# Two transformer layers with modulation: low-rank FFN weights summed inside setup, first elements' normed input made a phase earlier, and a new order of slots in the last phase

**Profiler page.** The page is one execution under the profiler, slowest core; times in us unless marked ns, Lnnn a source line. Parts: engine busy times, 40 slices in busy tenths (PEclk is TensorE's granted clock), DMA queues, the critical chain, the costliest instruction groups (busy, mean ns, idle before and its releaser), DMA issues. The chain is left out here.

```text
span 2126.5 us, 50311 instructions
## 1 busy us (share of the span) xinstructions
PE 1886.9 (89%) x16538; PEld 1526.7 (72%) x16538; DVE 1404.7 (66%) x4197; ACT 1066.2 (50%) x2001; POOL 539.0 (25%) x802
## 2 busy tenths in 40 slices
PE   5799999999999999949799999996988988988985
PEld 4567667676766676637789999994777777777774
DVE  4678778787877787725456666664666666666662
ACT  1366566566656665524433333333565565655642
POOL 2322222222322232210001111212223323233232
PEclk9899999999999999979999999997999999999996
DMA  2444444444444444249721111101211101001000
GB/s 101 86 86 97 92 93 96 89 96 93 96 89 94 93 96 84 54 102 200 179 78 40 58 41 39 39 31 38 86 34 56 42 32 64 32 32 64 23 34 33
DMA packets 76532, 154.87 MB, mean 73 GB/s; under 512 B 18829, under 2 KB 30566, under 8 KB 76134
## 3 DMA queue, kind: packets, MB, share of 16 engines
q1 hardware_dynamic: 74342, 152.63, 29.8%
q10 hardware_dynamic: 2048, 0.53, 0.1%
HBM read 77.00 MB, written 25.23 MB: 48 GB/s over the span
## 5 line engine op out<-in xcount | busy, mean ns | idle before, releaser
L582 DVE CUSTOM_DVE_ANT_0 soft_nat<-soft_nat,soft_neg_mask 128x512 f32<-128x512 f32 (+3 forms) x1024 | 478.9, 516 | 145.5 <-PE soft_nat L655 131.4
L509 ACT ACTIVATE soft_pT<-soft_st 128x512 f32<-128x512 f32 x640 | 375.2, 598 | 322.5 <-PE soft_st L670 320.6
L487 POOL TENSOR_SCALAR_AFFINE_SELECT soft_pT<-soft_pT 128x256 f32<-128x256 f32 (+1 forms) x384 | 177.2, 483 | 614.1 <-ACT soft_pT L509 574.6
L670 PE MATMUL soft_st<-soft_pack 97*128 97x512 f32 (+3 forms) x1024 | 291.8, 347 | 27.5 <-DMA soft_pack<-soft_mrow 25.3
L655 PE MATMUL soft_nat<-soft_pack 96*128 96x512 f32 (+3 forms) x1024 | 283.2, 338 | 14.2 <-DVE soft_mcol L582 7.6
L655 PEld LDWEIGHTS soft_nat<-soft_pack 96*128 96x128 f32 x1024 | 176.6, 194 | 60.3 <-issue 27.3
L670 PEld LDWEIGHTS soft_st<-soft_pack 97*128 97x128 f32 x1024 | 167.0, 192 | 51.5 <-DMA soft_pack<-soft_mrow 44.8
L1684 ACT ACTIVATE ffn_g<-ffn_up 128x512 f32<-128x512 f32 x128 | 76.7, 599 | 221.8 <-PE ffn_up L1731 220.9
L684 PE MATMUL soft_pv<-soft_pT,soft_vaug 128*32 128x512 f32 (+3 forms) x2048 | 167.8, 446 | 1.5 <-ACT soft_oT L524 1.5
L956 POOL TENSOR_SCALAR_AFFINE_SELECT lin_pT<-lin_pT 128x512 f32<-128x512 f32 x128 | 78.6, 635 | 304.8 <-ACT lin_pT L982 304.8
L1744 PE MATMUL ffn_down<-ffn_w_hi,ffn_g_lo 128*128 128x256 f32 x512 | 144.9, 283 | 0.0
(11 more groups left out here) (230 smaller groups left out, 4311.3 us busy)
## 6 DMA issues: line engine op xcount, KB each, us to landing
soft_pack<-soft_split SPq DMA_DIRECT2D x768, 64.0 KB, 2.4
soft_ln_x<-in_x SPq DMA_DIRECT2D x16, 512.0 KB, 3.6
soft_xres<-in_x SPq DMA_DIRECT2D x16, 512.0 KB, 3.9
x_after<-soft_xres SPq DMA_DIRECT2D x16, 512.0 KB, 2.7
comp_raw<-in_b SPq DMA_DIRECT2D x32, 256.0 KB, 5.2
comp_raw<-in_a SPq DMA_DIRECT2D x32, 256.0 KB, 5.0
ffn_x<-x_after SPq DMA_DIRECT2D x16, 512.0 KB, 4.0
x_after<-ffn_x SPq DMA_DIRECT2D x16, 512.0 KB, 2.9
```

The source lines that it names most:

```text
L487: e.affine_select(out=part, in_=part, pattern=[[0, part.shape[1]], [1, P]], compare_op=ALU.is_ge, fill=0.0, base=0, channel_multiplier=-1) ...
L509: e.activation(dst, bank[:], ACT.Exp, scale=float(HD) ** -0.5).then_inc(s[f"exp{i}_done"], 1)
L582: mm = e.tensor_tensor_reduce(bank[:, at:at + keys], bank[:, at:at + keys], neg_mask[:, S - keys:S], 1.0, LOWEST, ALU.add, ALU.max, cols[: ...
L670: mm = e.matmul(bank[:, at:at + S - P * t], pack[0:rows, 1, hd, P * t:P * t + P], pack[0:rows, 0, hd, P * t:S], start=True, stop=True, ski ...
```

**Timings so far.**

| | us |
|---|---|
| median of 3 runs | 2124.82 |
| lowest and highest | 2123.64, 2127.17 |
| the profiled execution | 2128.23 |
| its span in the trace | 2126.5 |
| TensorE busy | 1886.9 (89%) |
| VectorE busy | 1404.7 (66%) |
| ScalarE busy | 1066.2 (50%) |
| GpSimd busy | 539.0 (25%) |
| SyncE's first load for softmax behind setup | 40.10 |
| softmax's last store | 928.83 |
| FFN's first load | 1055.67 |
| tail's first load | 1452.69 |

**Computes.**

```python
mod = (silu(c) @ wmod).reshape(16, 6, 1, 256)   # sa, ca, ga, sb, cb, gb
h = layernorm(x) * (1 + ca) + sa
x = x + ga * attention(h)
h = layernorm(x) * (1 + cb) + sb
x = x + gb * ffn(h)
```

```python
W = einsum('k,kir,kro->io', w, A[idx], B[idx])   # A: 64 x d_in x 64, B: 64 x 64 x d_out
```

**Change tried.**

`compose` is gone as a step of its own. Its 32 slots are worked in `setup_phase`, between the modulations: SyncE issues one transfer of 64 partitions by 5 KB per product (the host concatenates A and B), the raw ring stays eight and that of the split parts is four. ScalarE's and VectorE's slots and SyncE's are unrolled; TensorE has 20 slots static and the last 12 in a hardware loop of three. The sums go to memory in float32 (`summed`, two times 1 MB). `ffn_phase` reads them into the tail of `res.x` and splits them in its body -1. Both the softmax phase's and the tail's element 0 have their h made by the phase before (transposes, `modulate`, `split`), and "hT" is skipped in body -1. GpSimd's preparation in softmax is reordered. The tail gets a new `PLAN`, new slots for statistics, roots, `normalise` and the adds, and the last element a second `x2`. `bodies` gets an argument that keeps its default.

```diff
                     if p == 2 and valid(b - 1, n):
+                        if isinstance(b, int) and b == 1:
+                            e.wait_ge(sums_stored, 32)
...
             e.memset(neg_mask[:], 0.0).then_inc(s["ones_set"], 1)
...
             e.memset(mcol[:], 0.0).then_inc(s["ones_set"], 1)
+            e.wait_ge(s["ones_set"], 3)
+            for G in range(2):
+                pads(G)
+            def rest():
+                for G in range(2, 4):
+                    pads(G)
+                for i in range(2):
+                    e.memset(vaug[i][:, :, :, HD:32], 1.0).then_inc(s["ones_set"], 1)
+                    e.wait_ge(s["ones_set"], i + 4)
...
             def body(b, par, half_b):
+                if isinstance(b, int) and b == 0:
+                    rest()
...
+                            if step == "hT" and not (isinstance(bb, int) and bb == 0):
...
                     e.wait_ge(s["v_done"], 2 * (bg + 1))
+                    if isinstance(bg, int) and (bg, G) == (0, 0):
+                        e.wait_ge(s["ones_set"], 5)
...
+    x2 = m.sb("x2", [P, 2, T, D])
...
+    def sum_of(b):
+        return x2[:, 1 if isinstance(b, int) and b == n - 1 else 0]
...
-    PLAN = [(0, "scores", 0, 0, None), (1, "nrm", 3, -1, 0), (1, "qk", 2, 0, 1), (2, "kv", 0, 0, 2), (3, "hT2", 0, -2, 0),
-            (4, "values", 0, 0, None), (5, "hT2", 1, -2, 1), (5, "qk", 3, 0, 2), (6, "aT", 0, -1, 0), (6, "aT", 1, -1, 1),
-            (7, "scores", 1, 0, None), (8, "nrm", 0, 0, 2), (9, "o", 0, -1, 0), (10, "hT", 0, 1, 1), (11, "hT", 1, 1, 2),
-            (11, "out", 0, -2, 0), (12, "out", 1, -2, 1), (13, "values", 1, 0, None), (14, "o", 1, -1, 2),
-            (15, "scores", 2, 0, None), (16, "kn", 1, 0, 0), (16, "nrm", 1, 0, 1), (17, "qk", 0, 1, 2), (18, "kv", 1, 0, 0),
-            (20, "values", 2, 0, None), (23, "scores", 3, 0, None), (24, "nrm", 2, 0, 1), (24, "qk", 1, 1, 2),
-            (25, "v", 0, 1, 0), (27, "values", 3, 0, None), (28, "v", 1, 1, 1), (29, "kn", 0, 1, 2)]
-    STATISTICS = (0, 4, 5, 6)
-    STATISTICS2 = (18, 18, 20, 20)
-    ACT_STEPS = {"scores": (("copy", 1),), "values": (("oT", 2),), "hT": (("hT", 1),), "hT2": (("hT2", 1),), "v": (("v", 2),),
-                 "aT": (("aT", 1),), "kn": (("kn", 1),), "qk": (("ex", 1), ("km", 4))}
+    PLAN = [(0, "scores", 0, 0, None), (1, "nrm", 3, -1, 0), (2, "qk", 2, 0, 1), (2, "kv", 0, 0, 2), (3, "aT", 0, -1, 0),
+            (4, "values", 0, 0, None), (6, "aT", 1, -1, 1), (6, "hT2", 0, -2, 2), (7, "qk", 3, 0, 0), (8, "scores", 1, 0, None),
+            (9, "nrm", 0, 0, 1), (9, "hT2", 1, -2, 2), (10, "o", 0, -1, 0), (11, "values", 1, 0, None), (13, "hT", 0, 1, 1),
+            (13, "hT", 1, 1, 2), (14, "o", 1, -1, 0), (15, "scores", 2, 0, None), (16, "kn", 1, 0, 1), (17, "nrm", 1, 0, 2),
+            (17, "out", 0, -2, 0), (18, "kv", 1, 0, 1), (19, "out", 1, -2, 2), (20, "values", 2, 0, None), (22, "qk", 0, 1, 0),
+            (23, "scores", 3, 0, None), (24, "nrm", 2, 0, 1), (25, "qk", 1, 1, 2), (28, "v", 0, 1, 0),
+            (27, "values", 3, 0, None), (28, "v", 1, 1, 1), (29, "kn", 0, 1, 2)]
+    STATISTICS = (10, 11, 12, 13)
+    STATISTICS2 = (22, 22, 25, 25)
...
-                since(e, s["y_done"], 2 * (b - 1) + i + 1)
-                e.tensor_tensor(x2[:, rows, :], xres[:, rows, :], gated[:, rows, :], ALU.add).then_inc(s["x_done"], 1)
+                if not isinstance(b, int) or b < n - 1:
+                    since(e, s["y_done"], 2 * (b - 1) + i + 1)
+                e.tensor_tensor(sum_of(b)[:, rows, :], xres[:, rows, :], gated[:, rows, :], ALU.add).then_inc(s["x_done"], 1)
...
-                    if slot_ == 11 and valid(b + 2, n):
+                    if slot_ == 15 and valid(b + 2, n):
                         norm.rsqrt(e, b + 2)
-                    if slot_ == 22 and valid(b - 1, n):
...
-                    if slot_ in (14, 16) and valid(b - 2, n):
-                        add2(b - 2, (slot_ - 14) // 2)
-                    if slot_ in (15, 18) and valid(b - 1, n):
-                        i = (slot_ - 15) // 3
+                    if slot_ in (20, 22) and valid(b - 2, n):
+                        add2(b - 2, (slot_ - 20) // 2)
+                    if slot_ in (21, 23) and valid(b - 1, n):
+                        i = (slot_ - 21) // 2
...
-                    if slot_ in (13, 14, 15, 16) and valid(b + 2, n):
-                        norm.normalise(e, b + 2, slot_ - 13)
-                    if slot_ in (23, 24, 25, 26) and valid(b - 1, n):
-                        norm2.normalise(e, b - 1, slot_ - 23)
+                    if slot_ in (18, 19, 20, 21) and valid(b + 2, n):
+                        norm.normalise(e, b + 2, slot_ - 18)
+                    if slot_ in (2, 3, 4, 5) and valid(b - 2, n):
+                        norm2.normalise(e, b - 2, slot_ - 2)
...
+    PAIRS = TOPK // 2
+    SLOTS = 2 * PAIRS
+    RAW, RING = 8, 4
+    WIDTH = (D, F)
+    idx = m.sb("idx", [1, 2, TOPK], U32)
+    wcol = m.sb("wcol", [P, 2, PAIRS])
+    raw = m.sb("raw", [P, RAW, D + F])
+    sums = [m.sb("sum", [P, C * F])[:], late[:].rearrange("p i t d -> p (i t d)")]
+    part = [m.sb(f"ab_{x}", [P, RING, D + F], F32R) for x in ("hi", "lo")]
...
+                e.dma_start(ct[i][:], c_in[i].rearrange("(c p) b -> p c b", p=P)).then_inc(s["c_loaded"], 16)
+            e.dma_start(wm[0][:], wmod_in[0].rearrange("(c p) j -> p c j", p=P)).then_inc(s["wm_loaded0"], 16)
             norm.load(e, 0)
-            weights.load(e, lambda i: stage[:, i])
+            e.wait_ge(s["picked"], 6 * ROUNDS)
+            for first in range(0, SLOTS, RAW):
+                f = first // PAIRS
+                _, chosen = nc.values_load_multi_w_load_instructions(
...
+                for r in range(RAW):
+                    if first:
+                        e.wait_ge(s["split_done"], 2 * (first + r - RAW + 1))
+                    for half in range(2):
+                        e.dma_start(raw[64 * half:64 * half + 64, r, :],
+                                    ab[f, ds(chosen[2 * r + half], 1)].rearrange("o r x -> (o r) x")).then_inc(
+                            s[f"ab_loaded{r}"], 16)
+                if first == 0:
+                    e.dma_start(wm[1][:], wmod_in[1].rearrange("(c p) j -> p c j", p=P)).then_inc(s["wm_loaded1"], 16)
+                if first == RAW:
+                    weights.load(e, lambda i: stage[:, i])
...
+            e.wait_ge(s["summed"], 4)
+            e.dma_start(summed[0], sums[0]).then_inc(sums_stored, 16)
...
+            e.wait_ge(sums_stored, 16)
+            e.wait_ge(s["summed"], 8)
+            e.dma_start(summed[1], sums[1]).then_inc(sums_stored, 16)
...
-            e.wait_ge(s["loaded"], 64)
+            e.wait_ge(s["c_loaded"], 32)
...
+            for slot in range(SLOTS):
+                split_hi(slot)
+                if slot == PAIRS + RING - 1:
+                    sum_up(0)
+                if slot == PAIRS + RING + 1:
+                    e.wait_ge(s["mods_done"], 4)
+                    for c in range(C):
+                        norm.modulate(e, 0, c, acc[0][c])
+            sum_up(1)
...
-            weights.split(e, lambda i: stage[:, i])
-            for i in range(2):
...
+            for slot in range(SLOTS):
+                split_lo(slot)
+                if slot == PAIRS + RING + 3:
+                    for c in range(C):
+                        norm.split(e, 0, c, 0)
+                if slot in (2, 10):
+                    modulation(slot // 8)
+                if 20 <= slot < 28 and slot % 2 == 0:
+                    weights.split_piece(e, lambda i: stage[:, i], slot // 2 - 10)
...
+            def multiply(slot, r, f):
+                wa = WIDTH[f]
+                first = isinstance(slot, int) and slot % PAIRS == 0
+                if first and f == 0:
+                    e.wait_ge(s["spread_done"], 2)
+                if first and f == 1:
+                    e.wait_ge(s["mods_done"], 8)
+                    e.wait_ge(s["guard"], 6)
+                e.wait_ge(s["split_done"], slot * 2 + 2)
...
+            STATIC = PAIRS + RING
+            for slot in range(STATIC):
+                if slot in (0, 8):
+                    modulation(slot // 8)
+                multiply(slot, slot % RING, slot // PAIRS)
+            e.wait_ge(s["summed"], 4)
+            for c in range(C):
+                norm.transpose(e, 0, c, acc[0][c])
+            with e.Fori(0, (SLOTS - STATIC) // RING) as i:
                 for r in range(RING):
+                    multiply(i * RING + (STATIC + r), r, 1)
...
-def compose(nc, m, w_ab, w1, w2, picked):
...
-    RING = 8
-    SLOTS = TOPK // 2
-    ROUNDS = SLOTS // RING
-    WIDTH = ((D, F), (F, D))
...
+    late = res.x[:, n - 4:n].rearrange("p b t d -> p (b t d)")
+    sums = [late[:, f * C * F:(f + 1) * C * F] for f in range(2)]
...
+            for f in range(2):
+                e.dma_start(sums[f], summed[f]).then_inc(s[f"sums_loaded{f}"], 16)
```

(54 more changed lines are left out.)

216 lines of the change are left out of this document (75 added, 141 removed).

**After the run.** Run time went down by 3.6%.

The changed kernel takes 2051.02 us in the median of four runs (2049.12 to 2053.71). Beside it the kernel before had 2125.99, and the ratio is 0.9641, with a 95% interval of 0.961 to 0.9671. The forecast was 2053, and it is met. Its parts are met less well: softmax took 11 us more than the sum had for it, the tail 21 less, and that these two errors nearly cancel is luck. The profiled execution took 2049.12 us with a span of 2047.4, 79.1 less than the span before.

What follows compares the result with a forecast made beforehand. Elements stood idle during setup and the weight sum, and TensorE, held by VectorE's results, set the tail's pace. Terms summed to -72, taking the profiled 2128.2 to 2056, so the median to 2053 us; range 2022 to 2095.

Steps and rivals of the forecast that it cites:

- Setup and the weight sum: Old setup and the weight sum between phases become one longer setup of 130.9 us in place of 163.1: -32.2.
- Softmax start: Start of softmax: h is ready, so projection and first scores come earlier behind setup's end: -7.5, bounds -4 to -9.
- FFN start and end: FFN: added copies, differences and loads ahead of the first up product, +1.5; eight transposes at its end, +1.0.
- Tail start: Start of the tail: a bank wait, eight transposes and an h go: -3.8, bounds 0 to -5.
- Tail order: Tail's new order: 4.64 us of waits go, 1.9 new and 0.5 jitter stay; 2.2 per element, -33.
- Drain: End of the tail: the last `out` comes behind `o` with one more add behind it: +2, bounds -1 to +5.
- the fifth: Rival in the tail: all the waits go with no new one, -70, giving 2016; chance 0.04.
- The first: Rival in the tail: new waits replace the old and its order gives nothing, 2086; chance 0.12.
- the second: Rival in setup: transfers or stalls bound it, ending it at 150, 19 later, giving 2072; chance 0.10.
- The collision of adds and features: Rival in the tail: POOL's adds and VectorE's feature copies wait on each other, 19 lost, giving 2072; chance 0.08.
- POOL's mask behind four adds: Rival in the tail: the last group's mask queues behind adds, making values 3 late in every element, 2138; chance 0.03.

Runs made afterwards that it cites:

- the one-pass run: Changed kernel with only the high parts' pass of three in TensorE's setup weight-sum products, splits and transfers kept; setup ended at 125.22 us in one run.

**Why the prediction was right, and where it wasn't.**

- **Setup and the weight sum, -32.2: -29.9.** The mechanism and the bound hold. The sum had nothing for waits between slots, and they came to 4.8, for splits behind the transfers. Against them stand 0.4 at the start (11.1, where 11.5 was taken) and the 2.1 for the loop (three trips at 0.75 are 2.25), which the trace doesn't show. That leaves about the 2.0 that setup took longer. The 125 at which the transfers alone would be done is what the one-pass run shows. Over the nine runs with this setup it ended at 131.4 in the mean, so half a microsecond off.
- **Softmax start, -7.5: first scores 8.8 earlier, the phase 3.6 longer.** This is the step that failed. The start itself went as worked out, and without loops the phase would have been some 12 shorter. What the step put at nothing is that the change moves the softmax loops to another place in the code. The prediction priced a jump at 0.75 us from the tail and applied it to setup's loop alone, where it cost nothing to see. In softmax the loops cost 32.8 us from first store to last after, and two of them 14.7 before. By whole phases it is 27.5 and 11.5, 16.0 more, and 16.0 - 12.4 is the 3.6 that was measured.
- **FFN start and end, +2.5: +2.9,** with `up` 1.6 later where 1.5 was taken.
- **Tail start, -3.8:** v is 3.9 earlier.
- **Tail order, -33: -3.8 per element and not -2.2,** some -57 in 15. The term that was mis-sized is what stays behind: 1.9 of new waits and 0.5 kept for jitter. The three old waits, 4.64, went as forecast. Of the new ones `o` 0 behind the features of k came at 0.46 per element where 0.7 was taken, and `out` 0 behind a gated copy at 0.44 where 0.8 was; `o` 1 behind its bank, 0.4, and the jitter did not come. 4.64 - 0.90 = 3.74 is what was measured but for 0.06. TensorE's idle time per element is (316.40 - 312.62) / 9 = 0.42 in all.
- **Drain, +2:** mis-sized, and in another place. The tail is 55.6 shorter, and 3.9 at its start with 57.0 of pace would be 60.9, so 5.3 came back, just beyond the bound of +5. It lies ahead of the first output store, which comes 113.25 behind the tail's first load after 111.90, though v is 3.9 earlier. It is the new order's: with the old one back that store comes 3.1 earlier behind FFN's last (114.1 after 117.2). The likely reason, tried by no run, is that GpSimd's `add2` now stands at slots 20 and 22, not 14 and 16. At the end itself the kernel before had a stop of 3.24 us without a releaser at 2079.09, which the new one lacks and the run with the old order has again (3.26 at 2050.14). Its cause is open.
- **Rivals.** In the tail the fifth, that all waits go with no new one (-70), was nearer to the -57 than the forecast's -33. The first, that the new order gives nothing, and the second, transfers that end setup at 150, did not come. The collision of adds and features did not show: 0.42 us of idle time per element leaves no room for one of 1.26. POOL's mask behind four adds delayed nothing: no wait of TensorE for it is in the list.

So 2053 came near 2051 with an error of -21 in the tail, one of +11 in softmax and one of +2 in setup. They leave 7 us between the spans; the medians are nearer, as the profiled execution lies 1.9 below its median and the one before lay 3.4 above.

**What to carry to other kernels.**

A phase that a change doesn't touch can still change its time: look for rows of the engines with "issue" and over a microsecond, one per trip of a loop, and write the loop out on every engine, not on the first that shows them alone, as one engine's stop can hide another's. When one order by hand is replaced by another, the floor is the busy time of the engine that sets the pace; work out how far the new order is from it before keeping something back for jitter. A sum that comes out right is no proof of its terms: set them against the trace one by one.

**What was not expected of the hardware.**

- A stop at a loop's jump was 3.3 to 3.6 us on TensorE (3.3 to 3.8 over all runs with that code), 2.0 to 2.4 on VectorE and 2.1 to 2.4 on ScalarE. With 375 or so more instructions ahead of it TensorE's was 1.9 to 2.3. Loops of TensorE in setup, FFN and tail showed none over 1 us.
- The stops cost more than TensorE's standing still: behind each of its five the granted clock was 0.50 for 4 us, and a pair of elements took 109.2, not 102.4, 6.8 where TensorE stood for 3.4. That is the price of all engines' loops; with TensorE's alone written out it is 106.0, so 3.2 of the 6.8 went with that one.
